# A macaron transformer block: all loads on one queue, the gate and up weights as three overlapping chunks of 128 rows

### What is the reference?

```python
def fp4_quant_dequant(x):                      # blocks of 16 along the last dim
    xb = x.reshape(shape[:-1] + (shape[-1] // BLOCK, BLOCK))
    scale = jnp.maximum(jnp.max(jnp.abs(xb), axis=-1, keepdims=True) / 6.0, 1e-12)
    idx = jnp.searchsorted(_MID, jnp.abs(xb / scale))
    return (_GRID[idx] * jnp.sign(xb / scale) * scale).reshape(shape)

def fp4_linear(x, w):
    return jnp.einsum('bsk,nk->bsn', fp4_quant_dequant(x), fp4_quant_dequant(w))

def ffn(x, w_gate, w_up, w_down):              # 128 -> 352 -> 128
    h = jax.nn.silu(fp4_linear(x, w_gate)) * fp4_linear(x, w_up)
    return fp4_linear(h, w_down)

def reference(x, w_qkv, w_o, w_gate, w_up, w_down):      # x: (8, 512, 128), float32
    x = x + 0.5 * ffn(layernorm(x), w_gate, w_up, w_down)
    x = x + attention(layernorm(x), w_qkv, w_o)          # causal, 16 query heads, 4 key heads, RoPE, q and k normed
    return x + 0.5 * ffn(layernorm(x), w_gate, w_up, w_down)
```

### What was edited?

All loads are issued by SyncE, in the order gate, tokens 0 to 127, up, tokens 128 to 511, down and then as before. The gate and up weights are one request each: chunk c of three holds the rows 112c to 112c + 127 in the 128 partitions, so that 16 rows are in two chunks at each seam, 384 rows of 512 B in place of 117 of 1,536 B and a last one of three times 512 B. The transposes put the chunks 112 columns apart, the shared columns are written twice with the same numbers, and the copy to SBUF is one plain block of 352 columns. ScalarE issues no load.

```diff
--- before.py
+++ after.py
@@ -16,7 +16,8 @@
     FC = -(-FF // P)
     FP, LAST = FC * P, FF - (FC - 1) * P
 
-    WP = -(-FF // FC)
+    WP = P
+    STEP_ROWS = (FF - WP) // (FC - 1)
     HD, G = 8, 4
     H = w_o.shape[0] // HD
     J = H // G
@@ -264,11 +265,10 @@
                    lambda n: behind(WBIG_BANK[n], FP, WB)[0:(WP, WP, P)[n]], lambda n: weight(wscale, n, WB),
                    lambda n: weight(winv, n, WB), lambda n: weight(wscale, n, WB), lambda n: weight(wq, n, FP))
 
-        last_rows = lambda buf, n: cols(buf, n, FP)[WP - 1:WP].rearrange("p (c k) -> p c k", c=FC)
-        last_row = lambda w: w[FF - 1:FF, :].unsqueeze(1).to_broadcast([1, FC, P])
-
-        by_chunk = lambda ap, n: ap if n == 2 else ap.rearrange("k (c p) -> k p c", p=P)[:, 0:WP, :]
-        by_row = lambda ap, n: ap if n == 2 else ap[:, 0:FC * WP].rearrange("k (p c) -> k p c", c=FC)
+        three_rows = lambda w: bass.AP(w.tensor, w.offset, [[P, WP], [STEP_ROWS * P, FC], [1, P]])
+        rows_of = lambda buf, n: cols(buf, n, FP)[0:WP].rearrange("p (c k) -> p c k", c=FC)
+
+        w_cols = (FF, FF, FP)
         qx = Quant((s_xc, s_xmax, s_xscale, s_xinv, s_xdiv, s_xmag, s_xsum, s_xcode, s_xrs, s_xdeq),
                    lambda u: bank(XC_BANK[u], D), lambda u: cols(xa, u % NT, D), lambda u: bank(XBIG_BANK[u], D),
                    lambda u: cols(xt, u % NT, D), lambda u: behind(XBIG_BANK[u], D, XB), lambda u: cols(xscale, u, XB),
@@ -283,10 +283,10 @@
 
         @block.sync
         def _(sp):
-            whole = FC * (WP - 1)
             xv, xd = x_in.rearrange("(t p) d -> p t d", p=P), x[:, :].rearrange("p (t d) -> p t d", d=D)
-            sp.dma_start(wraw[0:WP - 1, 0:FP], w_gate[0:whole, :].rearrange("(p c) k -> p (c k)", c=FC)).then_inc(l_gate, 16)
-            sp.dma_start(last_rows(wraw, 0), last_row(w_gate)).then_inc(l_gate, 16)
+            sp.dma_start(rows_of(wraw, 0), three_rows(w_gate)).then_inc(l_gate, 16)
+            sp.dma_start(x[:, 0:D], x_in[0:P, :]).then_inc(l_x0, 16)
+            sp.dma_start(rows_of(wraw, 1), three_rows(w_up)).then_inc(l_up, 16)
             sp.dma_start(xd[:, 1:NT, :], xv[:, 1:NT, :]).then_inc(l_xrest, 16)
             sp.dma_start(wraw[:, 2 * FP:2 * FP + FF], w_down).then_inc(l_down, 16)
             sp.dma_start(wqkv_sb[:, :], w_qkv).then_inc(l_wqkv, 16)
@@ -406,13 +406,6 @@
 
         @block.scalar
         def _(act):
-            def load_weights():
-                whole = FC * (WP - 1)
-                act.dma_start(last_rows(wraw, 1), last_row(w_up)).then_inc(l_up, 16)
-                act.dma_start(x[:, 0:D], x_in[0:P, :]).then_inc(l_x0, 16)
-                act.dma_start(wraw[0:WP - 1, FP:2 * FP],
-                              w_up[0:whole, :].rearrange("(p c) k -> p (c k)", c=FC)).then_inc(l_up, 16)
-
             def load_table(n, function):
                 if n == 0:
                     act.wait_ge(half_made, 1)
@@ -424,7 +417,7 @@
 
             def evac_w(n):
                 act.wait_ge(*s_wT.done(n))
-                act.activation(by_row(cols(wT, n, FP), n), by_chunk(bank(W_BANK[n], FP), n), ACT.Copy,
+                act.activation(cols(wT, n, FP)[:, 0:w_cols[n]], bank(W_BANK[n], w_cols[n]), ACT.Copy,
                                scale=0.5 if n == 2 else 1.0).then_inc(s_wTe.of(n), 1)
 
             def evac(signal, of, n, dst, src):
@@ -507,7 +500,7 @@
                 act.activation(probs[:, at:at + PAIR * J * P], psum[:, first:first + PAIR * 512], ACT.Exp,
                                scale=ATT_SCALE).then_inc(s_exp.of(n), 1)
 
-            load_weights(); load_table(0, ACT.Silu); evac_x0(0); square_x(0); magnify(qw, 0); magnify(qx, 0)
+            load_table(0, ACT.Silu); evac_x0(0); square_x(0); magnify(qw, 0); magnify(qx, 0)
             evac_x0(1); evac_x0(2); evac_x0(3); magnify(qw, 1); square_x(1); evac_w(0); square_x(2); evac_x(0)
             magnify(qx, 1); magnify(qw, 2); magnify(qx, 2); square_x(3); evac_w(1); silu(0); evac_x(1)
             magnify(qx, 3); silu(1); evac_x(2); silu(2); magnify(qh, 0); evac_x(3); evac_wqkv(); magnify(qh, 1)
@@ -539,7 +532,7 @@
 
             def block_max(q, n, *emptied):
                 if q is qw:
-                    dve.wait_ge((l_gate, l_up, l_down)[n], (32, 32, 16)[n])
+                    dve.wait_ge((l_gate, l_up, l_down)[n], 16)
                     if n == 2:
                         dve.wait_ge(w_padded, 1)
                 else:
@@ -778,11 +771,12 @@
                     pe.matmul(bank(place, P), ident[:, :], ident[:, :], start=True, stop=True)
 
             def transpose_w(n, *emptied):
-                rows = (WP, WP, P)[n]
+                rows, step = ((WP, STEP_ROWS), (WP, STEP_ROWS), (P, P))[n]
                 pe.wait_ge(*s_wdeq.done(n))
                 free(emptied)
                 for c in range(FC):
-                    ins = pe.transpose(bank(W_BANK[n])[:, c * P:c * P + rows], cols(wq, n * FC + c, P)[0:rows],
+
+                    ins = pe.transpose(bank(W_BANK[n])[:, c * step:c * step + rows], cols(wq, n * FC + c, P)[0:rows],
                                        ident[0:rows, 0:rows])
                 ins.then_inc(s_wT.of(n), 1)
 
```

### What does the profiler show before the change?

One profiled execution on the slowest core, in us unless ns is written; L12 is line 12 of the kernel. 1 busy time (PEld: TensorE's weight loads), 2 busy tenths in 40 slices (PEclk: granted clock), 3 DMA queues, 4 the chain that ended last, 5 costly groups with the idle time before them and its releaser, 6 DMA issues.

```text
span 75.8 us, 1426 instructions; the slowest of 8 cores (74.1 to 75.8 us)
## 1 busy us (share of the span) xinstructions
PE 65.2 (86%) x401; PEld 41.6 (55%) x401; DVE 55.8 (74%) x220; ACT 52.4 (69%) x131; POOL 43.2 (57%) x93
## 2 busy tenths in 40 slices
PE   0906997899899899879997999999999998599970
PEld 0905986555467669335453273256223576499960
DVE  0330799989999999999867457576437999999820
ACT  0341467854683899999999997999799347566330
POOL 5540279888749966649488950493244047674700
PEclk9999999999999999999999999999999999999999
DMA  0497100000000000000000000000000000000021
GB/s 5 114 172 202 36 0 0 0 0 0 4 4 0 13 0 0 0 0 0 0 0 0 0 0 0 13 0 0 0 0 0 0 9 0 0 0 0 29 75 35
DMA packets 1975, 1.35 MB, mean 18 GB/s; under 512 B 320, under 2 KB 1968, under 8 KB 1968
## 3 DMA queue, kind: packets, MB, share of 16 engines
q1 hardware_dynamic: 1688, 1.02, 5.4%
q10 hardware_dynamic: 280, 0.25, 1.8%
HBM read 1.00 MB, written 0.26 MB: 17 GB/s over the span
## 4 chain that ended last, share of the span: by engine, by line
PE 47%; DVE 17%; issue 15%; POOL 14%; ACT 3%; POOLq 0%; DVEq 0%
PE psum L936 13%; PE psum L924 6%; PE psum L878 5%; PE psum L841 4%; POOL wq L329 3%; PE psum L850 3%; PE psum L832 3%; POOL rstd L336 3%; POOL xq L329 2%; PE psum L944 2%; DVE psum L548 2%; DVE h L626 2%; POOL wa L323 2%; PE psum L818 2%; PE psum L824 1%
## 5 line engine op out<-in xcount | busy, mean ns | idle before, releaser
L507 ACT ACTIVATE probs<-psum 128x1024 f32<-128x1024 f32 x20 | 19.4, 1031 | 0.6 <-PE psum L924 0.6
L778 PE MATMUL psum<-ident 128*128 128x128 f32 x46 | 9.5, 346 | 1.9 <-POOL ident L309 1.9
L336 POOL TENSOR_TENSOR rstd<-vareps,half 128x1 f32<-128x1 f32 x8 | 4.4, 549 | 11.3 <-ACT square L464 11.3
L936 PE MATMUL psum<-probs,v_sb 128*32 128x512 f32 x80 | 10.2, 601 | 0.5 <-DVE o_tok L726 0.4
L778 PEld LDWEIGHTS psum<-ident 128*128 128x128 f32 x46 | 8.4, 256 | 2.4 <-POOL ident L309 1.9
L323 POOL TENSOR_TENSOR ha<-h,hinv 128x352 f32<-128x352 f32 (+2 forms) x10 | 6.6, 667 | 4.7 <-DVE hinv L558 4.5
L391 POOL TENSOR_SCALAR_AFFINE_SELECT probs<-probs 128x1024 f32<-128x1024 f32 x6 | 6.5, 1092 | 1.4 <-ACT probs L507 1.4
L832 PE MATMUL psum<-wT,xT 128*128 128x352 f32 (+2 forms) x20 | 6.8, 430 | 0.5 <-ACT xT L432 0.4
L924 PE MATMUL psum<-qT,kT 32*128 32x512 f32 x40 | 6.5, 493 | 0.7 <-DVE kT L585 0.7
L474 ACT ACTIVATE sg<-psum 128x352 f32<-128x352 f32 (+2 forms) x10 | 3.9, 402 | 3.9 <-PE psum L832 3.9
L329 POOL TENSOR_TENSOR hq<-ht,hscale 128x352 f32<-128x352 f32 (+2 forms) x8 | 5.0, 636 | 2.2 <-DVE ht L574 2.2
(11 more groups left out here) (130 smaller groups left out, 165.7 us busy)
## 6 DMA issues: line engine op xcount, KB each, us to landing
out<-x_out SPq DMA_DIRECT2D x4, 64.0 KB, 1.6
x<-x_in SPq DMA_DIRECT2D x1, 192.0 KB, 4.4
wraw<-in_L_ffn_w_down SPq DMA_DIRECT2D x1, 176.0 KB, 5.6
wraw<-in_L_ffn_w_gate SPq DMA_DIRECT2D x1, 175.5 KB
wraw<-in_L_ffn_w_up ACTq DMA_DIRECT2D x1, 175.5 KB
wqkv_sb<-in_L_attn_w_qkv SPq DMA_DIRECT2D x1, 96.0 KB, 5.3
x<-x_in ACTq DMA_DIRECT2D x1, 64.0 KB, 4.2
wo_sb<-in_L_attn_w_o SPq DMA_DIRECT2D x1, 64.0 KB, 4.8
```

Source lines behind the costliest of these rows:

```text
L336: pool.tensor_tensor(rstd[:, u:u + 1], vareps[:, u:u + 1], half[:, 0:1], ALU.pow).then_inc(s_rstd.of(u), 1)
L507: act.activation(probs[:, at:at + PAIR * J * P], psum[:, first:first + PAIR * 512], ACT.Exp, scale=ATT_SCALE).then_inc(s_exp.of(n), 1)
L778: pe.matmul(bank(place, P), ident[:, :], ident[:, :], start=True, stop=True)
L936: ins = pe.matmul(bank(PV_BANK[t])[g * ROWS:(g + 1) * ROWS, :], cols(v_sb, kt * G + g, ROWS), group_probs(m, g), start=m == FIRST_STEP[t], ...
```

### What were the times without the change?

| | |
|---|---|
| time, median of 3 (lowest to highest) | 77.16 us (76.88 to 77.33) |
| the profiled execution: time, span of its slowest core | 77.48 us, 75.8 us |
| spans of the 8 cores | 74.1 to 75.8 us |
| granted TensorE clock, all cores | 0.999 to 1.000 |
| busy: PE, DVE, ACT, POOL | 65.2, 55.8, 52.4, 43.2 us |
| chain that ended last | PE 47%, DVE 17%, issue 15%, POOL 14%, ACT 3% |
| DMA packets | 1975, 1.35 MB |
| queue q1 (SyncE's), q10 (ScalarE's) | 1688 packets and 1.02 MB, 280 packets and 0.25 MB |

### What happened to the run time?

Change in run time: -1.1%.

The changed kernel takes 76.16 us (median of 4, 75.90 to 76.66), the kernel before 77.16 (76.88 to 77.33): ratio 0.989, 95% interval 0.984 to 0.994, so it is faster, by 1.0 us between the medians and by 1.1% in the ratio. The direction was forecast, and the time lies in the range, but the gain is about half of the 1.9 us that was forecast. Ratios and intervals compare the faster state of each kernel, medians and ranges are of all its executions.

The account below looks back on a forecast made before the run. The prediction took the kernel's start to be bound by its loads, most by tokens 0 to 127. Landing near 4.5 instead of 6.37 us, they gave 77.16 - 1.9 = 75.3 us, range 74.5 to 76.5.

Parts of the forecast that it names:

- The direction: Whole kernel: the change was forecast to make it faster, chance 0.86, against 0.08 the same and 0.06 slower.
- That the tokens' landing bounds the start: Kernel start: TensorE's first transpose waits until 6.37 us for tokens 0 to 127, and the chain to GpSimd's root follows.
- Why the tokens land earlier: Tokens' load: second on SyncE, behind only the gate weights, issued 0.86 us earlier, with two one-row loads fewer.
- The landing time: Tokens 0 to 127: 256 KB through at about 4.0 us, plus 0.5 to signal, so near 4.5 instead of 6.37.
- The loads behind: Up and down weights: through at about 5.1 and 6.9 us, keeping up with maxima starting at 6.8 and 8.8.
- The sum, 1.9 us: Whole kernel: the tokens' earlier landing taken off the time, 77.16 - 1.9 = 75.3 us.
- That the shift passes whole: GpSimd and VectorE after the root: almost no gaps, so the 1.9 us earlier start is carried to the end.
- The strongest way to the other side: Loads: one queue with three times the gate and up packets is slower, up weights 0.6 us late, about 77.8 us; slower 0.06.

### Why the prediction had the direction right and the size wrong

**Main cause of the measured gain.** With all loads on one queue, tokens 0 to 127 no longer share the DMA engines with tokens 128 to 511, which before were issued on the other queue in the same moment (2.10 against 2.01 to 2.15 us). They arrive 1.0 us earlier on the mean of the eight cores (first transpose at 4.32 instead of 5.33 us), and the latest core transposes them at 4.80 instead of 6.37. Two kernels show it. The kernel before with nothing changed but that all loads went to SyncE in this order, rows laid out as before, took 76.19 us, the whole gain. The kernel before with nothing changed but that tokens 128 to 511 and all behind them waited until tokens 0 to 127 had landed brought the first transpose to 4.54 us. It took 76.19 us on a chip where before took 76.58, so it is 0.5% faster (interval 0.15 to 0.9%); the changed kernel was not run on that chip.

**That the tokens' landing bounds the start: right.** GpSimd's division of the up weights moved by 1.08 us on the mean of the cores and that of the first hidden tile by 0.92, for 1.01 at the landing. Behind it every core of every kernel tried takes 57.2 to 57.5 us to the end.

**Why the tokens land earlier: the order right, the earlier issue not needed.** The prediction put the tokens ahead of everything but the gate weights, and named beside it an issue 0.86 us earlier and two one-row requests less. With one queue and the old requests they were issued at 2.10 us, as before, and still transposed at 4.44. What counts here is what is served along with them. The Trainium skill, in "DMA: Bandwidth & Descriptors", section "Issuing engines are not separate DMA queues", says that requests of different issuing engines run on the same 16 DMA engines and interleave. The trace agrees: with the 192 KB on the other queue held back, the 64 KB issued at the same time arrived 0.8 us earlier on the mean. An earlier issue helps where it puts the tokens ahead of that traffic: moved to the front of ScalarE's queue and nothing else changed, they were issued at 0.80 us and transposed at 3.90. That kernel did not keep the gain: its ten executions have a median of 77.43 us, and in 13 of 80 core spans the mean granted clock was 0.956 to 0.978.

**The landing time: the number right, its working by luck.** Tokens were forecast at 4.5 and came at 4.48 on core 3, 4.80 on core 4 and 4.32 on the mean. The forecast had 256 KB through at 4.0 us and 0.5 us from there to the signal. No run shows that 0.5. On core 4, 146 GB/s in the second slice had moved 272 KB by 3.7 us, and the tokens were there 1.1 us after that: as many bytes had moved earlier than forecast, and the landing came later behind them. Whether the signal took that long, or bytes of the up weights were already among the 272 KB, is open; the two errors nearly cancel.

**The loads behind: right.** The maxima of the up and down weights were forecast at 6.8 and 8.8 and started at 6.81 and 8.81 on core 3, without a wait for a load. (The slices put the down weights' bytes at about 7.1 us rather than the 6.9 of the forecast, which changes nothing.)

**The sum, 1.9 us: this step failed, by its size.** It took the shift of the profiled core, 6.37 to 4.48, for the shift of the time. That core was profiled because it was the slowest, and its tokens came last of all eight, 1.04 us behind the mean. Once it is cured another core is slowest. Over all executions the median span of the slowest core went from 75.40 to 74.45 us, 0.95 less, and the mean of the cores from 74.59 to 73.88. For the two profiled executions the sum closes:

| | us |
|---|---|
| landing on the slowest core, 6.37 to 4.48 (another core each time) | -1.89 |
| lost on the core that is slowest after, at the transposes of the gate weights | +0.6 |
| span of the slowest core, 75.8 to 74.5 | -1.3 |
| the profiled execution of before lay 0.32 us above its median, that of after 0.04 | +0.28 |
| time, 77.16 to 76.16 | -1.0 |

**That the shift passes whole: nearly, but not on the core that counts.** Ahead of the transposes of the gate weights TensorE runs two dummy products (of a constant matrix, to keep it busy). On one of the eight cores they took 1.06 us in place of 0.61, on two others 0.72 and 0.75, and on the first they held up the transposes: 0.6 us in all on the slowest core. The slowest profiled core of the two other kernels at 76.19 us shows the same, with 1.00 and 1.06 us. With one more dummy product ahead of the tokens they took 0.61 us on all eight cores, but the tokens could not be transposed before 4.16 us, and the time was 76.31 us, no better. Why they are slow on some cores stays open.

**The strongest way to the other side did not happen.** The fear was that three times as many packets for the gate and up weights make one queue slower than two. On one queue the old rows, three of them to a partition in one piece, took 76.19 us and the new rows 76.16.

**Why no more came from the tokens.** Putting them ahead of the gate weights brought the first transpose to 3.74 us on all cores, and the kernel took 77.13 us, 0.7% more than before on its chip. On 12 of 40 core spans the mean granted clock was 0.977; these have a mean of 75.2 us, the 28 others of 73.7, so the loss lies in the clock and not in the gate weights, whose maxima started 1.28 us later. On the profiled core the clock read 0.62 and 0.53 for the stretches 12 to 14 and 14 to 16 us, which is mostly TensorE's 1.2 GHz. The Trainium skill, "TensorE: Matmul & The Clock Gate", Part 1, says that the clock follows how busy TensorE has been. Within this execution the trace agrees: the three cores that fell were busy 3.26 to 3.64 of the 6 us ahead, the five others 3.81 to 4.60. But a core of the changed kernel with 3.96 did not fall, and one with five dummy products and 4.28 did. Which core falls in which execution stays open.

### What carries over to other kernels?

Before a row of the slowest core goes into a sum, read the same row on the other cores: if that core is slow because of this very wait, the gain is that of the mean and of the next slowest core, here 1.0 us and not 1.9. For the load that the start hangs on, look at what other queues issue beside it: one queue in the order of need brought its use from 5.33 to 4.44 us, and the less urgent loads held back to 4.54. And a still earlier start may cost more than it gives: with the tokens used 0.6 us earlier than in the changed kernel, the granted clock fell on 12 of 40 core spans and the kernel was slower than before.

### What did the runs show of the hardware that was not expected?

- The first use of one 64 KB load differed by 1.9 us between the cores of one execution with two queues in use (4.49 to 6.37 us), and by 1.1 us with one (3.74 to 4.80). With one queue the four executions of the old rows lay within 0.32 us of each other, 76.07 to 76.39; the 19 of before beside them between 76.59 and 78.12.
- A request for one row, read three times, holds its issuing engine longer than one of 192 KB: before, 1.30 us on ScalarE and 0.77 on SyncE, against 0.42 for the gate matrix, before and after.
- ScalarE's queue carried 280 packets before: 117 + 128 + 3 rows and 32 more. With two requests over 128 partitions each it carried 544: 128 + 384 rows and also 32 more, which is 16 for each request. So the requests over 117 partitions and over one share 16 between them; that the first is spread over 13 DMA engines and not 16 would fit, but is not shown. The old rows cost nothing measurable here (76.19 against 76.16 us).
- The granted clock of the trace reads 1.00 for stretches in which the same two dummy products take 1.06 us on one core and 0.61 on another, so this slower rate is seen in the durations and not in that row.
